# A checkerboard in place of a triangle: which blocks of a symmetric factor are stored, and which are transposed when they are summed

## The chip, the cores and the metric

One core of one Trainium2 chip runs the whole program. The metric is the device time of one execution in microseconds (us); lower is better. The engines are named as in the profile: PE is the matrix engine, DVE the vector engine, ACT the scalar engine, POOL the general engine, and SP the engine that here only issues DMA transfers.

## The reference

Four graph layers over 4096 nodes with 128 features, each followed by a residual sum and a layer norm. Only the third, a hyperbolic attention layer, is touched:

```python
local_t = logmap(h[:, None, :], h[None, :, :])
scores = h_t @ att_wl
scores = scores[:, None] + (h_t @ att_wr)[None, :] + att_b[0]
adj_att = jax.nn.sigmoid(scores) * adj
support_t = jnp.einsum('ij,ijd->id', adj_att, local_t)
```

`logmap` of a pair of nodes is a combination of the two nodes' vectors whose weight holds a factor F that depends on the distance of the pair alone, so F is a symmetric 4096 x 4096 matrix. The layer comes down to sums over j of sigmoid(score) x adj x F x (a row of node j), for every node i.

## The kernel before

The nodes are cut into 8 chunks of 512 (`CH`), so F is 8 x 8 blocks of 512 x 512. Two stages of the program bear on the change.

**Factor stage.** It makes one half of F and stores it in DRAM. It runs in 72 turns (`NFP`), each over two tiles of 128 nodes j (a pair `g`) and one chunk `c` of nodes i, in the order of the list `factor_turns`. In a turn PE forms the distances (L737, L738), DVE bounds them (L1582), POOL squares (L513), ACT takes logarithms and exponentials (L1011, L1020, L1021, L1027), DVE adds and multiplies (L1590, L1599), and SP sends the result out (L441, L446). The last turn of a column is half as wide (`is_half`), since half of the diagonal block follows from the other half. During the last 16 turns SP also starts loads for the next stage (the table `early`: rows of the nodes at L419, and the first four factor tiles at L404 or L407), each behind a wait that the buffer it fills is no longer read.

**Stage of the sums.** It runs over 128 tiles, 16 for each chunk c of nodes i; a tile n is the pair `jp` of 128-node tiles against chunk c (`n = 16 c + jp`), and belongs to block (jp // 2, c). If that block is stored, SP loads it as it is: a *direct* tile. If it isn't (`is_lower`), SP loads the mirrored block and PE transposes it: a *transposed* tile. Block (c, c) gives one direct and one transposed pair. Before, blocks on and above the diagonal are stored, so chunk c has 2c + 1 direct tiles, and then 15 - 2c transposed ones: chunk 0 has 15 transposed tiles, chunk 7 has one. In all there are 64 of each.

The steps of tile n get short names here, used from now on:

- X(n), for a transposed tile only: 8 transposes on PE into PSUM (L756).
- W(n): DVE multiplies the sigmoids, which ACT has made (L1048), by the factor (L1628), read from PSUM after X(n) or from the loaded buffer.
- K(n): DVE multiplies the result by the adjacency (L1636).
- S(n): 8 matmuls on PE that add the tile into the sums of the chunk (L776). The profile counts 16 passes for them, two for each fp32 matmul.

Each engine runs its program in order. PE's order is, for each n, X(n + 2) if that tile is transposed, then S(n), which waits for K(n). DVE's order is W(n + 1), then K(n). W(n) of a transposed tile waits for X(n) (`tf_ready`); S(n - 4) must have read the buffer that W(n) writes (`NW` = 4); a factor load waits until the tile four before it has left its buffer (`NFIN` = 4).

Of the kernel before, what the change touches and what calls it, by code (L numbers as in the profile page):

```python
# [78 lines left out]
def gnn_stack(nc, x, adj, beta, W1, b1, W2, b2, W3, b3, hW, hb, att_wl, att_wr, att_b,  # L79
# [4 lines left out]
    NCH = N // CH  # L84
# [11 lines left out]
    with ctx:  # L96
# [48 lines left out]
        def area(start, size, dt=F32):  # L145

            return arena[:, start:start + size] if dt == F32 else arena[:, start:start + size].bitcast(dt)
# [44 lines left out]
        fac = [area((32 + 4 * b) * KW, 4 * KW) for b in range(2)]  # L192
# [43 lines left out]
        def sums3(c, part):  # L236
# [11 lines left out]
        f_blocks = f_d.rearrange("r c -> (r c)").rearrange("(a b h p j x) -> a b h p j x",  # L248
                                                          a=NCH, b=NCH, h=2, p=P, j=KT)
# [29 lines left out]
        NQ = NT // 4  # L279
        NF = NCH * (NCH + 1) // 2  # L280
        NFP = 2 * NF
        factor_turns = [(c, g) for c in range(NCH) for g in range(2 * (c + 1))]

        def is_half(n):

            c, g = factor_turns[n]
            return g == 2 * c + 1

        def stored_before(n):

            return 16 * sum(1 if is_half(i) else 2 for i in range(n % 2, n, 2))

        def turn_part(buf, n):

            return buf[:, 0:CH] if is_half(n) else buf


        def is_lower(n):

            c, jp = n // NP, n % NP  # L300
            return jp // 2 > c or jp == 2 * c + 1

        def lower_before(n):

            return sum(is_lower(i) for i in range(n))
# [13 lines left out]
        def _(sp):  # L319
# [44 lines left out]
            for g in range(NST, NTURN):  # L364
                c, jp = g // NP, g % NP
# [28 lines left out]
            def load_factor(n):  # L394

                c, jp = n // NP, n % NP
                q, half = jp // 2, jp % 2
                k = n - NFIN
                if k >= 0 and is_lower(k):
                    sp.wait_ge(s["tf_ready"], lower_before(k) + 1)  # L400
                elif k >= 0:
                    sp.wait_ge(s["tile_weighed"], k + 1 + NSIG)
                if is_lower(n):
                    sp.dma_start(fin[n % NFIN], f_blocks[c, q, half].rearrange("p j x -> p (j x)"))\  # L404
                        .then_inc(s[f"factor_in{n % NFIN}"], 16)
                else:
                    sp.dma_start(fin[n % NFIN].rearrange("p (h j x) -> p h j x", h=2, j=2),  # L407
                                 f_blocks[q, c][:, :, 2 * half:2 * half + 2, :].rearrange("h p j x -> p h j x"))\
                        .then_inc(s[f"factor_in{n % NFIN}"], 16)
# [3 lines left out]
            last = NFP - NP  # L413

            def load_rows(q, done):

                sp.wait_ge(s["dist_ready"], done)
                rows = slice(NT // 4 * q, NT // 4 * (q + 1))
                sp.dma_start(Th[:, rows, :], h_d.rearrange("p (t f) -> p t f", f=D)[:, rows, :])\  # L419
                    .then_inc(s["rows_in"], 16)  # L420

            def first_factor(k, done):

                sp.wait_ge(s["dist_ready"], done)
                for b in range(2):
                    sp.wait_ge(s[f"factor_stored{b}"], stored_before(6 + b))
                load_factor(k)

            early = {last + 1: lambda: load_rows(0, last + 5), last + 3: lambda: first_factor(0, last + 1),
                     last + 5: lambda: load_rows(1, last + 9), last + 7: lambda: first_factor(1, last + 8),  # L430
                     last + 9: lambda: load_rows(2, last + 13), last + 12: lambda: load_rows(3, NFP),
                     last + 13: lambda: first_factor(2, NFP), last + 14: lambda: first_factor(3, NFP)}
            n = 0
            for c in range(NCH):
                for g in range(2 * (c + 1)):
                    if n in early:
                        early[n]()
                    sp.wait_ge(s["factor_ready"], n + 1)
                    at = slice(2 * (g % 2), 2 * (g % 2) + 2)
                    if is_half(n):  # L440
                        sp.dma_start(f_blocks[g // 2, c, 1][:, at, :],  # L441
                                     turn_part(fac[n % 2], n).rearrange("p (j x) -> p j x", j=2))\
                            .then_inc(s[f"factor_stored{n % 2}"], 16)
                    else:
                        for half in range(2):
                            sp.dma_start(f_blocks[g // 2, c, half][:, at, :],  # L446
                                         fac[n % 2].rearrange("p (j h x) -> p h j x", h=2, j=2)[:, half])\
                                .then_inc(s[f"factor_stored{n % 2}"], 16)
                    n += 1
            for b in range(2):  # L450
                sp.wait_ge(s[f"factor_stored{b}"], stored_before(NFP + b))
            for n in range(NFIN, NCH * NP):
                load_factor(n)
                c = n // NP
# [1362 lines left out]
```

## Time and profile before

| | |
|---|---|
| median of 3 runs | 1586.94 us (1579.95 to 1589.41) |
| profiled execution | 1591.07 us |
| its span in the trace | 1589.2 us |
| PE busy in the span | 1297.4 us (82%) |
| DVE busy | 1227.0 us (77%) |
| ACT busy | 988.6 us (62%) |
| POOL busy | 145.4 us (9%) |

The table is read as an average over stages that have different limits. The trace shows where the stages lie: the factor stage from about 732 to 1020 us, the stage of the sums from 1020.7 to 1346.5 us.

### The profile page before, as it was taken

How to read it: one execution, taken by the hardware profiler on the slowest of the kernel's cores; microseconds unless marked ns; L12 is line 12 of the kernel's file. 1: busy time of each engine (PE TensorE's matmuls, PEld its weight loads, DVE VectorE, ACT ScalarE, POOL GpSimd, SP SyncE). 2: the span in 40 equal slices, each digit the busy share in tenths (PEclk: the TensorE clock that was granted, in tenths of full speed). 3: DMA queues.
4: the chain of work that ended last, by engine and by line, in shares of the span. 5: the costliest groups of instructions: out<-in, count | busy, mean ns of one | idle time of the engine just before them, and what ended most of it. 6: DMA issues, size and time to landing. Idle time of an engine off the chain costs nothing.

```text
span 1589.2 us, 24120 instructions
## 1 busy us (share of the span) xinstructions
PE 1297.4 (82%) x9319; PEld 935.6 (59%) x9319; DVE 1227.0 (77%) x2066; ACT 988.6 (62%) x1542; POOL 145.4 (9%) x91
## 2 busy tenths in 40 slices
PE   6999999999987998517887879699999998007797
PEld 5777777777765444513222222399998887006686
DVE  5787777777772224894888888789899999988994
ACT  6888888888862223453999999855555554532003
POOL 1000000000000000021444444200000000000000
PEclk9999999999996999656789898699999999558899
DMA  6455555554530000102334335666767774100001
GB/s 171 152 164 164 162 161 165 157 168 154 166 116 4 1 1 1 53 1 80 119 126 137 128 133 183 212 201 203 211 212 220 225 226 142 52 6 1 1 1 54
DMA packets 149173, 192.13 MB, mean 121 GB/s; under 512 B 8604, under 2 KB 120132, under 8 KB 148548
## 3 DMA queue, kind: packets, MB, share of 16 engines
q1 hardware_dynamic: 148868, 190.05, 37.8%
q8 instruction: 74, 1.21, 0.3%
q0 software_dynamic: 192, 0.54, 0.1%
q14 instruction: 39, 0.32, 0.1%
HBM read 146.76 MB, written 43.81 MB: 120 GB/s over the span
## 4 chain that ended last, share of the span: by engine, by line
PE 52%; DVE 20%; issue 10%; ACT 9%; POOL 7%; SPq 1%; DMA 0%; DVEq 0%; POOLq 0%; ACTq 0%
PE PS L621 13%; PE PS L594 9%; PE PS L776 8%; POOL arena L513 7%; PE PS L791 6%; PE PS L647 5%; ACT arena L1048 4%; DVE arena L1628 4%; PE PS L756 3%; DVE arena L1165 2%; DVE scal L1146 2%; DVE arena L1146 2%; PE PS L578 2%; PE PS L659 1%; DVE arena L1313 1%
## 5 line engine op out<-in xcount | busy, mean ns | idle before, releaser
L776 PE MATMUL PS<-T,arena 128*128 128x129 f32 x2048 | 259.0, 280 | 25.1 <-DVE arena L1636 25.1
L621 PE MATMUL PS<-A,arena 128*128 128x129 f32 x2048 | 261.9, 281 | 5.2 <-DVE arena L1313 5.1
L776 PEld LDWEIGHTS PS<-T,arena 128*128 128x128 f32 x2048 | 239.8, 192 | 38.3 <-DVE arena L1636 34.7
L1048 ACT ACTIVATE arena<-arena,scal 128x512 f32<-128x512 f32 x256 | 170.7, 715 | 142.2 <-DVE arena L1628 142.1
L621 PEld LDWEIGHTS PS<-A,arena 128*128 128x128 f32 x2048 | 240.3, 193 | 7.7 <-DVE arena L1313 6.0
L737 PE MATMUL PS<-T 128*128 128x512 f32 (+1 forms) x288 | 188.7, 743 | 46.6 <-DVE arena L1582 44.0
L1313 DVE TENSOR_TENSOR arena<-arena,adjT 128x1024 f32<-128x1024 f32 x128 | 156.7, 1225 | 83.0 <-ACT arena L921 82.6
L594 PE MATMUL PS<-T 128*128 128x512 f16 x768 | 187.4, 380 | 0.0
L1303 DVE SCALAR_TENSOR_TENSOR arena<-arena,PS 128x1024 f32<-128x1024 f32 x128 | 156.2, 1221 | 21.3 <-PE PS L594 8.4
L914 ACT ACTIVATE arena<-arena,scal 128x512 f32<-128x512 f32 x256 | 169.2, 710 | 0.0
L921 ACT ACTIVATE arena<-arena,par 128x1024 f32<-128x1024 f32 x128 | 159.0, 1242 | 0.3 <-DVE arena L1303 0.3
L1636 DVE TENSOR_TENSOR arena<-arena,adjT 128x1024 f32<-128x1024 f32 x128 | 155.7, 1217 | 0.0
L513 POOL TENSOR_TENSOR arena<-arena 128x1024 f32<-128x1024 f32 x72 | 129.5, 1798 | 169.3 <-DVE arena L1582 169.3
L791 PE MATMUL PS<-arena,adjT 128*128 128x256 f16 x1024 | 114.2, 276 | 11.2 <-DVE adjT L1711 10.7
L928 ACT CAST adjT<-PS 128x512 uint16<-128x512 f32 x128 | 74.9, 585 | 65.9 <-PE PS L578 65.9
L791 PEld LDWEIGHTS PS<-arena,adjT 128*128 128x128 fp8e4 x1024 | 101.1, 99 | 24.3 <-DVE adjT L1711 11.0
L594 PEld LDWEIGHTS PS<-T 128*128 128x128 f16 x768 | 75.2, 98 | 62.6 <-issue 0.6
L1599 DVE SCALAR_TENSOR_TENSOR arena<-PS,arena 128x1024 f32<-128x1024 f32 x72 | 83.9, 1165 | 33.4 <-ACT PS L1027 31.9
L737 PEld LDWEIGHTS PS<-T 128*128 128x128 f32 x288 | 50.1, 218 | 86.8 <-DVE arena L1582 56.4
L1628 DVE TENSOR_TENSOR arena<-arena,PS 128x1024 f32<-128x1024 f32 x64 | 78.1, 1221 | 25.4 <-PE PS L756 25.4
L647 PE MATMUL PS<-adjT,arena 128*64 128x512 fp8e4 x768 | 92.0, 393 | 4.9 <-DVEq L1446 4.1
L1582 DVE TENSOR_SCALAR arena<-PS 128x1024 f32<-128x1024 f32 x72 | 83.2, 1156 | 13.8 <-PE PS L738 13.8
(183 smaller groups left out, 1616.7 us busy)
## 6 DMA issues: line engine op xcount, KB each, us to landing
arena<-in_adj_dram SPq DMA_DIRECT2D x128, 512.0 KB, 3.7
A<-factor SPq DMA_DIRECT2D x128, 512.0 KB, 4.3
factor<-arena SPq DMA_DIRECT2D x136, 256.0 KB, 2.5
arena<-row_scalar SPq DMA_DIRECT2D x14, 256.0 KB, 4.4
A<-in_x_dram SPq DMA_DIRECT2D x4, 512.0 KB, 6.1
x_spill<-A SPq DMA_DIRECT2D x1, 2048.0 KB, 6.3
h_spill<-A SPq DMA_DIRECT2D x1, 2048.0 KB, 6.3
T<-h_spill SPq DMA_DIRECT2D x4, 512.0 KB, 5.0
```

Source lines behind the costliest of these rows:

```text
L513: pool.tensor_tensor(turn_part(isq[n % NB], n), z, z, ALU.mult).then_inc(s["square_ready"], 1)
L594: last = nc.tensor.matmul(PS[:, 2 * (n % 2) + jj, :], a[:, J * P:(J + 1) * P], b[:, c * CH:(c + 1) * CH], start=(k == 0), stop=(k == 2))
L621: last = nc.tensor.matmul(out_group(c, k), ring[n % NR][:, at:at + P], X1[:, J, :], start=(J == 0 and k in (0, KT - 1)), stop=(J == NT - 1 ...
L647: last = nc.tensor.matmul(PS[side:side + HW, half, :], hs[:, J, :], adjT[:, J, c * CH:(c + 1) * CH], start=(J < 2), stop=(J >= NT - 2))
L737: nc.tensor.matmul(o, T[:, J * P:(J + 1) * P], T[:, start:start + width], start=True, stop=False)
L776: last = nc.tensor.matmul(out2(c)[:, k // 2, k % 2, :], wbuf[n % NW][:, at:at + P], Trow1[:, J, :], start=(J == 0 and k % 2 == 0), stop=(J ...
L791: last = nc.tensor.matmul(PS[:, 2 * (c % 2) + k // 2, (k % 2) * 2 * D:(k % 2 + 1) * 2 * D], adjT[:, J, at:at + P], hs3[:, J, :, :].rearran ...
L914: ins = nc.scalar.activation(ring[n % NR][:, jj * CH:(jj + 1) * CH], lnn_b[c % 2], ACT.Tanh, scale=0.5, bias=S("half_ln")[:, J:J + 1])
L921: nc.scalar.activation(ring[n % NR], ring[n % NR], ACT.Exp, scale=par[:, BETAS:BETAS + 1], bias=par[:, NABS:NABS + 1]).then_inc(s["exp_rea ...
L1048: nc.scalar.activation(sig[n % NSIG][:, jj * CH:(jj + 1) * CH], srow[c % 2], ACT.Sigmoid, bias=S("sc_j")[:, J:J + 1]).then_inc(s["sig_read ...
L1303: V.scalar_tensor_tensor(out=ring[n % NR], in0=ring[n % NR], scalar=1.0, in1=PS[:, 2 * (n % 2):2 * (n % 2) + 2, :].rearrange("p b f -> p ( ...
L1313: V.tensor_tensor(e, e, adjU[:, 2 * jp:2 * jp + 2, c * CH:(c + 1) * CH], ALU.mult)\
```

## The change

The stored half is no longer the triangle. A block (q, c) off the diagonal is stored if q < c and q + c is even, or if q > c and q + c is odd. Of every mirrored pair of blocks still exactly one is stored, and there are still 64 direct and 64 transposed tiles, but now two direct and two transposed tiles follow each other in every chunk: 7 or 9 of 16 are transposed. The factor turns go over the same pairs of chunks in the same order, with the sides swapped where the mirrored block is the stored one; the half-width turns stay at the same places. The table `early` gets other places and other waits, since the last 16 turns now read other parts of the buffers that the loads fill. No instruction is added or taken away.

```diff
--- before.py
+++ after.py
@@ -279,7 +279,17 @@
         NQ = NT // 4
         NF = NCH * (NCH + 1) // 2
         NFP = 2 * NF
-        factor_turns = [(c, g) for c in range(NCH) for g in range(2 * (c + 1))]
+
+        def is_stored(q, c):
+
+            return q == c or (q < c) == ((q + c) % 2 == 0)
+
+        def sides(a, m):
+
+            return (a, m) if is_stored(a, m) else (m, a)
+
+        factor_turns = [(sides(a, m)[1], 2 * sides(a, m)[0] + h)
+                        for m in range(NCH) for a in range(m + 1) for h in range(2)]
 
         def is_half(n):
 
@@ -298,7 +308,7 @@
         def is_lower(n):
 
             c, jp = n // NP, n % NP
-            return jp // 2 > c or jp == 2 * c + 1
+            return not is_stored(jp // 2, c) or jp == 2 * c + 1
 
         def lower_before(n):
 
@@ -426,27 +436,24 @@
                     sp.wait_ge(s[f"factor_stored{b}"], stored_before(6 + b))
                 load_factor(k)
 
-            early = {last + 1: lambda: load_rows(0, last + 5), last + 3: lambda: first_factor(0, last + 1),
-                     last + 5: lambda: load_rows(1, last + 9), last + 7: lambda: first_factor(1, last + 8),
-                     last + 9: lambda: load_rows(2, last + 13), last + 12: lambda: load_rows(3, NFP),
-                     last + 13: lambda: first_factor(2, NFP), last + 14: lambda: first_factor(3, NFP)}
-            n = 0
-            for c in range(NCH):
-                for g in range(2 * (c + 1)):
-                    if n in early:
-                        early[n]()
-                    sp.wait_ge(s["factor_ready"], n + 1)
-                    at = slice(2 * (g % 2), 2 * (g % 2) + 2)
-                    if is_half(n):
-                        sp.dma_start(f_blocks[g // 2, c, 1][:, at, :],
-                                     turn_part(fac[n % 2], n).rearrange("p (j x) -> p j x", j=2))\
+            early = {last + 2: lambda: load_rows(0, last + 6), last + 4: lambda: first_factor(0, last + 6),
+                     last + 6: lambda: load_rows(1, last + 10), last + 8: lambda: first_factor(1, last + 8),
+                     last + 11: lambda: load_rows(2, last + 14), last + 13: lambda: load_rows(3, NFP),
+                     last + 14: lambda: first_factor(2, NFP), last + 15: lambda: first_factor(3, NFP)}
+            for n, (c, g) in enumerate(factor_turns):
+                if n in early:
+                    early[n]()
+                sp.wait_ge(s["factor_ready"], n + 1)
+                at = slice(2 * (g % 2), 2 * (g % 2) + 2)
+                if is_half(n):
+                    sp.dma_start(f_blocks[g // 2, c, 1][:, at, :],
+                                 turn_part(fac[n % 2], n).rearrange("p (j x) -> p j x", j=2))\
+                        .then_inc(s[f"factor_stored{n % 2}"], 16)
+                else:
+                    for half in range(2):
+                        sp.dma_start(f_blocks[g // 2, c, half][:, at, :],
+                                     fac[n % 2].rearrange("p (j h x) -> p h j x", h=2, j=2)[:, half])\
                             .then_inc(s[f"factor_stored{n % 2}"], 16)
-                    else:
-                        for half in range(2):
-                            sp.dma_start(f_blocks[g // 2, c, half][:, at, :],
-                                         fac[n % 2].rearrange("p (j h x) -> p h j x", h=2, j=2)[:, half])\
-                                .then_inc(s[f"factor_stored{n % 2}"], 16)
-                    n += 1
             for b in range(2):
                 sp.wait_ge(s[f"factor_stored{b}"], stored_before(NFP + b))
             for n in range(NFIN, NCH * NP):
```

PE's program in the stage of the sums, at the end of chunk 1 (the row that waits for `o2_copied` is the first of chunk 2): L756 is X, L776 is S, each written as its first instruction with its waits and the seven that follow. Before:

```order
L756 MATMUL PS<-ident,A 128x128 [waits tile_weighed,factor_in3]
L756 MATMUL PS<-ident,A 128x128 x7
L776 MATMUL PS<-T,arena 128x129 [waits c_ready]
L776 MATMUL PS<-T,arena 128x129 x7
L776 MATMUL PS<-T,arena 128x129 [waits c_ready]
L776 MATMUL PS<-T,arena 128x129 x7
L776 MATMUL PS<-T,arena 128x129 [waits c_ready]
L776 MATMUL PS<-T,arena 128x129 x7
L776 MATMUL PS<-T,arena 128x129 [waits c_ready,o2_copied]
L776 MATMUL PS<-T,arena 128x129 x7
```

The same place of the changed kernel, where X is L763 and S is L783:

```order
L783 MATMUL PS<-T,arena 128x129 [waits c_ready]
L783 MATMUL PS<-T,arena 128x129 x7
L763 MATMUL PS<-ident,A 128x128 [waits tile_weighed,factor_in2]
L763 MATMUL PS<-ident,A 128x128 x7
L783 MATMUL PS<-T,arena 128x129 [waits c_ready]
L783 MATMUL PS<-T,arena 128x129 x7
L763 MATMUL PS<-ident,A 128x128 [waits tile_weighed,factor_in3]
L763 MATMUL PS<-ident,A 128x128 x7
L783 MATMUL PS<-T,arena 128x129 [waits c_ready]
L783 MATMUL PS<-T,arena 128x129 x7
L783 MATMUL PS<-T,arena 128x129 [waits c_ready]
L783 MATMUL PS<-T,arena 128x129 x7
```

Before, a run of X and S in turn was followed by a run of S alone; now two X stand between the S of every four tiles, in the order S, X, S, X, S, S.

DVE's program near the same place, W (L1628, L1635 after the change) and K (L1636, L1643): W reads PS for a transposed tile and A for a direct one. Before:

```order
L1628 TENSOR_TENSOR arena<-arena,PS 128x1024 [waits c_used,sig_ready,tf_ready]
L1636 TENSOR_TENSOR arena<-arena,adjT 128x1024 [waits tile_weighed]
L1628 TENSOR_TENSOR arena<-arena,PS 128x1024 [waits c_used,sig_ready,tf_ready]
L1636 TENSOR_TENSOR arena<-arena,adjT 128x1024 [waits tile_weighed]
L1628 TENSOR_TENSOR arena<-arena,A 128x1024 [waits c_used,sig_ready,factor_in0]
L1636 TENSOR_TENSOR arena<-arena,adjT 128x1024 [waits tile_weighed]
L1628 TENSOR_TENSOR arena<-arena,A 128x1024 [waits c_used,sig_ready,factor_in1]
```

And after:

```order
L1635 TENSOR_TENSOR arena<-arena,PS 128x1024 [waits c_used,sig_ready,tf_ready]
L1643 TENSOR_TENSOR arena<-arena,adjT 128x1024 [waits tile_weighed]
L1635 TENSOR_TENSOR arena<-arena,PS 128x1024 [waits c_used,sig_ready,tf_ready]
L1643 TENSOR_TENSOR arena<-arena,adjT 128x1024 [waits tile_weighed]
L1635 TENSOR_TENSOR arena<-arena,A 128x1024 [waits c_used,sig_ready,factor_in2]
L1643 TENSOR_TENSOR arena<-arena,adjT 128x1024 [waits tile_weighed]
L1635 TENSOR_TENSOR arena<-arena,A 128x1024 [waits c_used,sig_ready,factor_in3]
L1643 TENSOR_TENSOR arena<-arena,adjT 128x1024 [waits tile_weighed]
L1635 TENSOR_TENSOR arena<-arena,PS 128x1024 [waits c_used,sig_ready,tf_ready]
```

The number of W that read PSUM is the same, but the two kinds now change places every two tiles; the order of W and K is as it was.

## Rows read from the trace of the kernel before

**Rows 1.** Busy time by stretch: PE, PEld, DVE, ACT, POOL, PEclk, DMA share, GB/s.

```profile
732.00:1008.00 276.00, 231.38 (x430) 63.21 (x431) 230.30 (x208) 256.50 (x277) 126.52 (x70) 0.83 0.39 131
1020.70:1346.50 325.80, 303.01 (x2544) 290.06 (x2544) 296.12 (x256) 174.47 (x271) 0.00 (x0) 0.99 0.66 207
1075.00:1101.00 26.00, 26.00 (x234) 25.90 (x234) 22.86 (x20) 12.48 (x20) 0.00 (x0) 1.00 0.64 203
1312.00:1335.00 23.00, 20.67 (x162) 18.65 (x161) 23.00 (x22) 14.18 (x23) 0.00 (x0) 1.00 0.74 232
```

**Rows 2.** Timeline, transposed tiles: start us, us, engine, line, operation, [idle before <-releaser].

```profile
1037.27 1.04 PE L756 MATMUL PS<-ident,A 128*128 128x128 f32 x8
1038.14 2.00 PE L776 MATMUL PS<-T,arena 128*128 128x129 f32 x16
1038.34 1.22 DVE L1628 TENSOR_TENSOR arena<-arena,PS 128x1024 f32<-128x1024 f32 x1 [0.30 <-PE PS L756]
1039.48 1.22 DVE L1636 TENSOR_TENSOR arena<-arena,adjT 128x1024 f32<-128x1024 f32 x1
...
1039.98 1.04 PE L756 MATMUL PS<-ident,A 128*128 128x128 f32 x8
...
1042.64 1.04 PE L756 MATMUL PS<-ident,A 128*128 128x128 f32 x8
```

**Rows 3.** Timeline, direct tiles of chunk 4.

```profile
1204.86 2.05 PE L776 MATMUL PS<-T,arena 128*128 128x129 f32 x16 [0.22 <-DVE arena L1636]
1205.86 1.22 DVE L1636 TENSOR_TENSOR arena<-arena,adjT 128x1024 f32<-128x1024 f32 x1
...
1206.99 1.22 DVE L1628 TENSOR_TENSOR arena<-arena,A 128x1024 f32<-128x1024 f32 x1
...
1207.13 2.05 PE L776 MATMUL PS<-T,arena 128*128 128x129 f32 x16 [0.22 <-DVE arena L1636]
```

**Rows 4.** Waits in the stage of the sums: us in total, times, longest us.

```profile
DVE arena L1628 <- PE PS L756: 25.4, 62, 2.3
PE PS L776 <- DVE arena L1636: 25.1, 65, 7.5
```

**Rows 5.** Timeline, from direct tiles to transposed ones in chunk 4.

```profile
1209.02 1.04 PE L756 MATMUL PS<-ident,A 128*128 128x128 f32 x8
...
1209.89 1.95 PE L776 MATMUL PS<-T,arena 128*128 128x129 f32 x16
1210.09 1.22 DVE L1628 TENSOR_TENSOR arena<-arena,PS 128x1024 f32<-128x1024 f32 x1 [0.75 <-PE PS L756]
...
1212.75 1.22 DVE L1628 TENSOR_TENSOR arena<-arena,PS 128x1024 f32<-128x1024 f32 x1 [0.31 <-PE PS L756]
```

**Rows 6.** Timeline, the start of the stage and its last sums.

```profile
1012.68 1.97 PE L756 MATMUL PS<-ident,A 128*128 128x128 f32 x8 [3.96 <-DVE arena L1582]
...
1025.80 3.60 PE L776 MATMUL PS<-T,arena 128*128 128x129 f32 x16 [7.46 <-DVE arena L1636]
...
1342.61 3.84 PE L776 MATMUL PS<-T,arena 128*128 128x129 f32 x32 [0.66 <-DVE arena L1636]
```

**Rows 7.** Timeline, SP's transfers between the two stages.

```profile
1011.91 0.41 SPq L404 DMA_DIRECT2D A<-factor  x1
...
1015.77 0.42 SPq L404 DMA_DIRECT2D A<-factor  x1
...
1020.18 0.33 SPq L441 DMA_DIRECT2D factor<-arena  x1
...
1023.49 9.79 SPq L404 DMA_DIRECT2D A<-factor  x5
```

**Rows 8.** DMA issues: engine, count, size of one, median us from issue to landing.

```profile
A<-factor SPq DMA_DIRECT2D x128, 512.0 KB, 4.3
```

**Rows 9.** Timeline, from transposed to direct tiles, chunk 2.

```profile
1107.13 1.05 PE L776 MATMUL PS<-T,arena 128*128 128x129 f32 x7 [0.66 <-DVE arena L1636]
```

## The prediction

> **What bounds the kernel now.** I read the busy time by stretch first, since the page's averages mix stages. The factor stage is ACT's: 256.50 us busy of 276.00, at a mean granted clock of 0.83, which is a mixture of the two levels, 1.2 and 2.4 GHz [rows 1]. The change swaps the sides of some of its blocks, and no instruction there changes its shape, so what can change is the stage of the sums: 325.80 us, with PE busy 303.01 and DVE 296.12, both close to full [rows 1]. An average cannot say which of two such engines sets the end. Two stretches can. Among transposed tiles PE is busy 26.00 of 26.00 us and DVE 22.86; among direct tiles DVE is busy 23.00 of 23.00 and PE 20.67 [rows 1]. So transposed tiles are PE's and direct ones DVE's, each with some slack on the other engine.
>
> The timelines give the step of each kind. Transposed: X starts at 1037.27, 1039.98 and 1042.64, so two tiles take 5.37 us and one 2.685. X(n) starts at 1037.27 and S follows at 1038.14, so X costs 0.87 us and S the other 1.815 [rows 2]. Direct: S starts at 1204.86 and 1207.13, a step of 2.27, and K and W follow each other by 1.13 (1205.86 to 1206.99), so the step is two DVE instructions [rows 3]. 64 tiles of each make 171.8 + 145.3 = 317.1 us. The first S, at 1.2 GHz, took 3.60 instead of 1.82, 1.78 more [rows 6], which gives 318.9. The trace has 320.65, from the first S at 1025.80 to the end of the last at 1342.61 + 3.84 [rows 6]. The 1.8 us between are the changes of kind and the last tile, so the steps account for the stage.
>
> **The promise of the change.** Of four tiles two are now transposed and two direct. PE then has 2 x 2.685 + 2 x 1.815 = 9.00 us of work and DVE 4 x 2.27 = 9.08. If the engines could be kept full, four tiles would take 9.08 us instead of 2 x 2.685 + 2 x 2.27 = 9.91: 0.83 us less, 26.6 us for the 32 groups of four. That is the gain to be had, and the question is whether the order of work lets the slack of one kind be used by the other.
>
> **The step of four tiles, worked out.** Call the tiles d1, d2 (direct), t1, t2 (transposed), and then d3, d4. PE's order is X(t1), S(d1), X(t2), S(d2), S(t1), S(t2), and then the next X(t1). DVE's is W(t1), K(d2), W(t2), K(t1), W(d3), K(t2), W(d4), K(d3). Four distances are needed. From the end of X to the start of W: 0.20 (1038.14 to 1038.34). From W to the next K: 1.14 [rows 2]. From K to the next W: 1.13. From K's start to the S that waits for it: 1.27 (1205.86 to 1207.13) [rows 3]. An S that had to wait takes a little longer until PE goes on: 1.89 (1207.13 to the X at 1209.02) [rows 3, 5]. With the end of X(t1) as 0:
>
> - W(t1) starts at 0.20 and K(d2) at 1.34. PE runs S(d1) to 1.82 and X(t2) to 2.69. S(d2) may start at 1.34 + 1.27 = 2.61, so it starts at 2.69 and ends at 4.50.
> - DVE would be ready for W(t2) at 2.47, but X(t2) ends at 2.69: W(t2) at 2.89, a wait of 0.42. Such a pair stands in the trace already: W at 1210.09 and the next at 1212.75, after a wait of 0.31 [rows 5].
> - K(t1) at 4.03, so S(t1) at 5.30. PE has been free since 4.50 and waits 0.80; it has no X to put in, since the next two tiles are direct. Its order is fixed, so it cannot take the X two groups on.
> - W(d3) at 5.16, K(t2) at 6.30, so S(t2) at 7.57, after another wait of 0.38.
> - X of the next t1 stands behind S(t2): it starts at 7.57 + 1.89 = 9.46 and ends at 10.33. DVE has done W(d4) at 7.43 and K(d3) at 8.57, is free at 9.70, and its next W waits until 10.53: 0.83.
>
> So one step of four takes 10.33 us, against 9.91 now. Both engines lose over a us: each waits for the other in turn, because X comes only two tiles ahead of its S and behind the S of the tile before. The waits of now are long runs of one kind: DVE's 25.4 us for X at 62 places, PE's 25.1 for K at 65 [rows 4]; both become larger, to about 32 x 1.25 = 40 and 32 x 1.18 = 38.
>
> **The sum.** 32 x 10.33 = 330.6, and 1.78 for the slow first S: 332.3 us against 320.65, so 11.7 us more. Where a chunk's diagonal block stands the pattern is two transposed, one direct, one transposed, two direct, with the same number of each; I take the same mean. The unknown here is the 1.89: if S takes 1.82 there too, the step is 10.26 and the sum 9.4. The lower end is nothing lost, which is the step of now.
>
> **What is moved at no cost.** Factor loads: the buffer of tile n is free again four tiles, some 10 us, before it is needed, and a load lands in 4.3 [rows 8]. After X(t1) at 0 its load is in at about 5, and needed at 9.46; if that cover of some 4.5 us were gone, X would wait and the step would grow by the excess. ACT has 174.47 us of work in 325.80 [rows 1]; its sigmoids are made two tiles ahead. Between the stages SP passes its stores and early loads in order. The first factor loads for tiles 2 and 3 were issued at 1011.91 and 1015.77; they now stand one store later, at about 1015.8 and 1019 to 1020 (the last store left at 1020.18) [rows 7]. With 4.3 us to land, tile 3 is in at 1024.5. It is direct now and is read by the fourth W, not before 1025.80 + 1.13, so I take nothing, and 3 us as the upper end. The slow first S keeps its place, since W(0) and K(0) do not change. Nothing between has more than one answer.
>
> The profiled execution was 1591.07 us, 1.87 over its span, and 4.1 over the median of the three runs. The sum made against it gives 1602.8; against the median 1586.94 it gives **1598.6**, which I round to 1598. By 9.4 instead of 11.7 it would be 1596.
>
> **Rivals.** *The slack is used* (0.06). If S, X, W and K ran so far apart that neither engine waited, the step would be 9.08: 26.6 us less, 1560. What speaks for it is the balance of 9.00 and 9.08. Against it, the waits follow from the written order, and those at the changes of kind stand in the trace as I use them [rows 5, 9].
>
> *Nothing to see* (0.10). The two waits of PE overlap differently than I have it, and the step stays between 9.8 and 10.1: minus 3.5 to plus 6 us, about 1588. The change of kind from transposed to direct, where PE waited 0.66 [rows 9], already bears out half of such a step, so I give it little.
>
> *The clock falls in the new waits* (0.08), the one that ends well slower. At the lower level S takes 3.60 and X 1.97 [rows 6], so four tiles would take 4 x 3.60 + 2 x 1.97 = 18.3 us, 8.0 more than 10.33. From 4.2 us beyond my sum the result is over 1% slower, so 5.4 us at the lower level would decide it; a tenth of the stage there, 32 us, would cost 25 us and give 1623. For it: the granted clock was a mean of 0.83 in the factor stage, where PE waits in every turn [rows 1]. Against it: with PE busy 20.67 of 23.00 us it stayed at 1.00 [rows 1], and PE's waits of 1.18 in 10.33 leave 89%, against that row's 90%. The Trainium skill, "TensorE: Matmul & The Clock Gate", Part 4: PE-mode transpose, says that transposes do not bring the full clock on as matmuls do; by that rule X and the waits around it would be idle time to the clock, and this rival would be the likely one. The trace doesn't bear the rule out here: in the stretch of transposed tiles, where X is 0.87 of each 2.685 us, the clock was 1.00 [rows 1, 2].
>
> *A late load* (0.04): 5 us or more beyond the sum, by the early loads or by a queue of SP that waits for a direct tile's W ahead of a transposed tile's load; 1604 or more. Loads at 207 GB/s and a DMA share of 0.66 leave room [rows 1].
>
> **How the numbers follow.** My forecast has 0.72. About 1% of this kernel, 16 us, is what a measurement can tell from no change; that bound lies at 1602.8, 4.8 over my number. I put 0.12 of the 0.72 above it, since the three runs of now spread over 9.5 us. Slower: 0.12 + 0.08 + 0.04 = 0.24. Same: 0.60 + 0.10 = 0.70. Faster: 0.06. The range leaves out the fast rival, most of the clock's, and the ends of the forecast: 1586 to 1608.
>
> **What would show it.** In the profile after: the stage of the sums is about 337 us long instead of 325.8. S starts in a pattern that repeats every 10.3 us, with waits of about 0.8 and 0.4 of PE for K, and about 0.8 and 0.4 of DVE for X in each. PE and DVE are busy for the same sums as now, both near 90% in every chunk, and no stretch has one of them full. The factor stage is as long as before. I am wrong if S's repeat every 9.1 us, if the clock leaves 1.00 between 1030 and 1346, or if DMA is named as what W or X waited for.

## The result, and the profile after

The changed kernel takes 1597.09 us (median of 18 runs, 1589.2 to 1602.09), against 1586.69 us before (18 runs, 1579.8 to 1592.11). The ratio is 1.0064, with a 95% interval of 1.0044 to 1.0085: 10.4 us slower, 0.6%, inside the 1% that I had called no change. The shortest and the longest execution moved as the median did, by 9.4 and 10.0 us. The forecast was 1598.

The profiled execution is one of the shorter ones, 1588.4 us of span, which is less than the 1589.2 shown of before. So the spans must not be compared; the stages must. The view of one line's instructions gives, as its last times before the shapes, where the first and the last start. For S of the changed kernel (L783) and for the last multiplication of each factor turn (L1606):

```profile
L783 PE MATMUL PS<-T,arena x2048: 272/275/552, 1014.5 to 1346.7; 128*128 128x129 f32 x187
```

```profile
L1606 DVE SCALAR_TENSOR_TENSOR arena<-PS,arena x72: 681/1225/1226, 739.2 to 1008.0; 128x1024 f32<-128x1024 f32 x64, 128x512 f32<-128x512 f32 x8
```

And the same two lines of the kernel before (L776, L1599):

```profile
L776 PE MATMUL PS<-T,arena x2048: 272/275/580, 1025.8 to 1346.2; 128*128 128x129 f32 x187
```

```profile
L1599 DVE SCALAR_TENSOR_TENSOR arena<-PS,arena x72: 679/1225/1226, 749.1 to 1019.5; 128x1024 f32<-128x1024 f32 x64, 128x512 f32<-128x512 f32 x8
```

From the start of the first S to the start of the last it is 332.2 us now, against 320.4: 11.8 more. The first S starts 11.3 us earlier, but the first result of the factor stage was already 9.9 us earlier, at 739.2 instead of 749.1; the last section comes to that. From the last multiplication to the first S it is 6.4 us here (6.3 before), so the moved loads of `early` cost nothing there. The timeline of four tiles of chunk 1 shows the new step, from the X of one group to that of the next:

```profile
1067.67 1.04 PE L763 MATMUL PS<-ident,A 128*128 128x128 f32 x8
1068.55 1.95 PE L783 MATMUL PS<-T,arena 128*128 128x129 f32 x16
1068.75 1.22 DVE L1635 TENSOR_TENSOR arena<-arena,PS 128x1024 f32<-128x1024 f32 x1 [0.74 <-PE PS L763]
1069.89 1.22 DVE L1643 TENSOR_TENSOR arena<-arena,adjT 128x1024 f32<-128x1024 f32 x1
...
1070.34 1.04 PE L763 MATMUL PS<-ident,A 128*128 128x128 f32 x8
1071.21 2.00 PE L783 MATMUL PS<-T,arena 128*128 128x129 f32 x16
1071.41 1.22 DVE L1635 TENSOR_TENSOR arena<-arena,PS 128x1024 f32<-128x1024 f32 x1 [0.30 <-PE PS L763]
1072.55 1.22 DVE L1643 TENSOR_TENSOR arena<-arena,adjT 128x1024 f32<-128x1024 f32 x1
...
1073.82 2.05 PE L783 MATMUL PS<-T,arena 128*128 128x129 f32 x16 [0.61 <-DVE arena L1643]
1074.82 1.22 DVE L1643 TENSOR_TENSOR arena<-arena,adjT 128x1024 f32<-128x1024 f32 x1
...
1076.09 2.05 PE L783 MATMUL PS<-T,arena 128*128 128x129 f32 x16 [0.22 <-DVE arena L1643]
...
1077.98 1.04 PE L763 MATMUL PS<-ident,A 128*128 128x128 f32 x8
1078.85 1.39 PE L783 MATMUL PS<-T,arena 128*128 128x129 f32 x11
```

With 1068.55, the end of X(t1), as 0, the times of the prediction can be read off: W(t2) at 2.86, S(t1) at 5.27, S(t2) at 7.54, the next X at 9.43, and the step 10.30. It repeats through the stage: from an S to the one four tiles on it is 10.2 to 10.7 us in the trace, but for the first four tiles, which take 12.8. The pairs of K and S at 1072.55 and 1073.82, and at 1074.82 and 1076.09, are the two places where PE waits for DVE; the two rows with L763 in brackets are where DVE waits for PE. The busy time by stretch, in the columns of [rows 1], for the factor stage, for the stage of the sums, for the same without its start and end, and for 26 us inside it:

```profile
728.00:995.30 267.30, 219.43 (x431) 61.02 (x431) 228.90 (x207) 255.25 (x276) 125.96 (x70) 0.88 0.41 134
1009.30:1346.90 337.60, 304.84 (x2552) 292.22 (x2552) 296.24 (x256) 174.43 (x270) 0.00 (x0) 0.98 0.65 202
1030.00:1346.00 316.00, 289.22 (x2448) 277.14 (x2448) 280.57 (x243) 162.64 (x252) 0.00 (x0) 1.00 0.65 202
1075.00:1101.00 26.00, 24.13 (x206) 23.12 (x206) 23.15 (x21) 13.37 (x21) 0.00 (x0) 1.00 0.66 203
```

The stage is 337.6 us long instead of 325.8, with the work that it had: PE 304.84 us and DVE 296.24, against 303.01 and 296.12. In the same 26 us before, all of them transposed tiles, PE was busy for 26.00. Now no engine is full: PE 24.13, DVE 23.15. From 1030 to 1346 the granted clock was 1.00. The waits of the stage answer to [rows 4]:

```profile
PE PS L783 <- DVE arena L1643: 38.8, 63, 11.2
DVE arena L1635 <- PE PS L763: 37.2, 63, 3.3
```

Both have grown, from 25.1 and 25.4. The longest wait of PE, 11.2 us, is the one for the first S (7.5 before), so without it PE's waits grew from 17.6 to 27.6 us. The first two S run one right after the other:

```profile
1014.46 6.79 PE L783 MATMUL PS<-T,arena 128*128 128x129 f32 x32 [11.24 <-DVE arena L1643]
```

They took 6.79 us together, where two at the full clock take 3.64.

### The profile page after: what moved, and what is told of

Read it like the earlier page. It is cut to its first block, busy times and chain, and to the rows that moved or that the text cites. A ratio compares the mean times of both kernels' runs of the same rounds, so it can differ in the third digit from the quotient of the medians.

```text
span 1588.4 us, 24120 instructions
## 1 busy us (share of the span) xinstructions
PE 1282.3 (81%) x9319; PEld 931.6 (59%) x9319; DVE 1227.2 (77%) x2066; ACT 988.6 (62%) x1542; POOL 145.5 (9%) x91
## 4 chain that ended last, share of the span: by engine, by line
PE 51%; DVE 22%; ACT 10%; issue 10%; POOL 6%; SPq 1%; DMA 0%; DVEq 0%; POOLq 0%; ACTq 0%
PE PS L628 13%; PE PS L601 9%; PE PS L783 8%; PE PS L798 6%; POOL arena L520 6%; PE PS L654 5%; DVE arena L1635 4%; PE PS L763 3%; DVE arena L1643 3%; ACT arena L1055 2%; DVE scal L1153 2%; DVE arena L1153 2%; DVE arena L1172 2%; PE PS L585 2%; PE PS L666 1%
## 5 line engine op out<-in xcount | busy, mean ns | idle before, releaser
L783 PE MATMUL PS<-T,arena 128*128 128x129 f32 x2048 | 260.1, 281 | 38.8 <-DVE arena L1643 38.8
L783 PEld LDWEIGHTS PS<-T,arena 128*128 128x128 f32 x2048 | 241.2, 193 | 51.7 <-DVE arena L1643 36.8
L744 PE MATMUL PS<-T 128*128 128x512 f32 (+1 forms) x288 | 178.7, 706 | 50.0 <-DVE arena L1589 47.2
L1643 DVE TENSOR_TENSOR arena<-arena,adjT 128x1024 f32<-128x1024 f32 x128 | 155.9, 1218 | 0.0
L798 PE MATMUL PS<-arena,adjT 128*128 128x256 f16 x1024 | 113.5, 274 | 11.3 <-DVE adjT L1718 10.7
L1606 DVE SCALAR_TENSOR_TENSOR arena<-PS,arena 128x1024 f32<-128x1024 f32 x72 | 83.9, 1166 | 33.6 <-ACT PS L1034 33.5
L1635 DVE TENSOR_TENSOR arena<-arena,PS 128x1024 f32<-128x1024 f32 x64 | 78.2, 1221 | 37.2 <-PE PS L763 37.2
```

The source lines that it names most:

```text
L744: nc.tensor.matmul(o, T[:, J * P:(J + 1) * P], T[:, start:start + width], start=True, stop=False)
L783: last = nc.tensor.matmul(out2(c)[:, k // 2, k % 2, :], wbuf[n % NW][:, at:at + P], Trow1[:, J, :], start=(J == 0 and k % 2 == 0), stop=(J ...
L798: last = nc.tensor.matmul(PS[:, 2 * (c % 2) + k // 2, (k % 2) * 2 * D:(k % 2 + 1) * 2 * D], adjT[:, J, at:at + P], hs3[:, J, :, :].rearran ...
L1643: V.tensor_tensor(w, w, adjU[:, 2 * jp:2 * jp + 2, c * CH:(c + 1) * CH], ALU.mult)\
```

## The experiments

All but two were timed against the kernel before; the other two ran once, and their trace is read. The compared length is always from the start of the first S to the start of the last, in the kernel's own trace (to the end of the last it is 0.3 us more), since that leaves out what differs between executions elsewhere.

**X three tiles ahead, checkerboard.** The changed kernel with one edit, where PE transposes:

```diff
             mirror(0)
             mirror(1)
+            mirror(2)
...
-                mirror(n + 2)
+                mirror(n + 3)
```

> The changed kernel with X three tiles ahead of its S instead of two: the next X then stands before S(t2), in a wait of PE, and not behind it. By my theory, that the order of X and S makes the step of 10.3 us, DVE becomes the one that is full: four tiles in about 9.08 us, from the first S to the end of the last 32 x 9.08 + 1.8 = 292 to 295 us instead of 332.2, PE's and DVE's waits for each other under 10 us each, and the whole about 28 us (1.7%) faster than before the change. By the rival that the instructions or the transfers themselves are slower when the kinds alternate, the step stays at 10 us or more and the stage above 325.

The ratio to the kernel before is 0.9792 (0.9741 to 0.9844), median 1550.23 us: faster, by 2.1% (1.6 to 2.6%). S, and PE's and DVE's waits for each other in the stage:

```profile
L784 PE MATMUL PS<-T,arena x2048: 272/275/552, 1013.7 to 1305.1; 128*128 128x129 f32 x187
```

```profile
PE PS L784 <- DVE arena L1644: 11.2, 1, 11.2
DVE arena L1636 <- PE PS L763: 1.8, 2, 1.1
```

S runs for 291.4 us, just under the range that I gave and 29.0 us less than before the change; the median gained 36.5, and the other 7.5 lie outside the stage. The 11.2 us are the one wait for the first S; after it the view has no wait of PE for DVE, and DVE waits 1.8 us in all for X. The busy time by stretch says the same:

```profile
1075.00:1101.00 26.00, 26.00 (x233) 25.70 (x232) 26.00 (x24) 15.52 (x25) 0.00 (x0) 1.00 0.66 228
```

PE and DVE are both full now, as the balance of 9.00 and 9.08 us per four tiles had promised. The stage has the same instructions as that of the changed kernel, and is 40.8 us shorter because X stands one S earlier in PE's order.

**X three tiles ahead, triangle.** The same two edits in the kernel before.

> The kernel before, with the triangle, and X three tiles ahead. Among transposed tiles PE is full already and among direct ones DVE, so steps of 2.685 and 2.27 us stay; only the changes of kind can gain, some 1 to 2 us at each of 14. From the first S to the end of the last 305 to 318 us instead of 320.4. If the place of X alone were the gain, without the checkerboard, it would come near the 293 of the other kernel.

The ratio is 0.9841 (0.9801 to 0.988), median 1561.37 us.

```profile
L777 PE MATMUL PS<-T,arena x2048: 272/275/422, 1015.6 to 1319.4; 128*128 128x129 f32 x187
```

S runs for 303.8 us, 16.6 less than before and just under what I expected; the median gained 25.4, so 8.8 of that lie outside the stage. The stage is 12.4 us longer than the checkerboard's with the same X. PE is full where tiles are transposed, DVE not:

```profile
1060.00:1090.00 30.00, 30.00 (x273) 30.00 (x272) 27.22 (x25) 15.16 (x24) 0.00 (x0) 1.00 0.62 211
```

So both parts count. X two ahead, the checkerboard costs 11.8 us; three ahead, it gives 12.4.

**Runs of four.** The changed kernel with another rule for the stored half:

```diff
         def is_stored(q, c):

-            return q == c or (q < c) == ((q + c) % 2 == 0)
+            if q == c:
+                return True
+            above = q // 2 == c // 2 or (q // 2 + c // 2) % 2 == 0
+            return above if q < c else not above
```

> The changed kernel with another rule for the stored half: runs of four transposed and four direct tiles in place of two and two (64 of each as always), X two ahead. By my theory the loss is per change of kind, so with half as many changes the stage falls back most of the way: about 325 us from the first S to the end of the last, against 332.2 of the checkerboard and 320.4 of the triangle, 0.3% slower than before the change. By the rival that alternating as such slows instructions, or that work done sets the time, it stays near 332.

The ratio is 1.0028 (0.9999 to 1.0058), median 1590.27 us: about as forecast, and hardly to be told from the kernel before.

```profile
L786 PE MATMUL PS<-T,arena x2048: 272/275/583, 1024.8 to 1349.9; 128*128 128x129 f32 x187
```

325.1 us: 7.1 less than the checkerboard, 4.7 more than the triangle. The kinds of tile, their number and the look-ahead are as in the changed kernel; which blocks are stored is different, and with it how often the kinds change. Going through the 128 tiles, the kind changes 15 times in the triangle, 35 times here and 71 times in the checkerboard, so each change above the triangle's costs 0.23 us here and 0.21 us there. The loss goes with the changes.

**Half of each load.**

```diff
-                    sp.dma_start(fin[n % NFIN], f_blocks[c, q, half].rearrange("p j x -> p (j x)"))\
+                    sp.dma_start(fin[n % NFIN][:, 0:CH], f_blocks[c, q, half][:, 0:2, :].rearrange("p j x -> p (j x)"))\
...
-                    sp.dma_start(fin[n % NFIN].rearrange("p (h j x) -> p h j x", h=2, j=2),
-                                 f_blocks[q, c][:, :, 2 * half:2 * half + 2, :].rearrange("h p j x -> p h j x"))\
+                    sp.dma_start(fin[n % NFIN][:, 0:CH].rearrange("p (j x) -> p j x", j=2),
+                                 f_blocks[q, c][0][:, 2 * half:2 * half + 2, :])\
```

> The changed kernel with each factor load cut to half of its bytes (256 KB); the other half of the buffer keeps what the tile before left there, so the factor is not the reference's. By my theory transfers are hidden and the stage stays at 332 us within 1, with the same waits. By the rival that late loads make the new waits, the stage is shorter by 5 us or more.

```profile
A<-factor SPq DMA_DIRECT2D x128, 256.0 KB, 2.7
```

```profile
L783 PE MATMUL PS<-T,arena x2048: 272/275/554, 1024.8 to 1356.0; 128*128 128x129 f32 x187
```

```profile
PE PS L783 <- DVE arena L1643: 38.9, 63, 11.2
DVE arena L1635 <- PE PS L763: 36.2, 63, 2.3
```

It took 1601.01 us in its one execution. The loads landed in 2.7 us instead of 4.3, S ran for 331.2 us instead of 332.2, and the waits of PE and DVE stayed within 1 us (38.8 and 37.2 with whole loads). Late loads are not what the step of 10.30 us is made of.

**X four tiles ahead.** The edit of the first experiment with `mirror(3)` and `n + 4`.

> The checkerboard with X four tiles ahead. DVE was without a wait at three ahead (291.4 us from the first S to the end of the last), so by the order theory nothing is left to gain: 291 us at best. Against it, a factor buffer comes free only when the tile four before it has left it, so X four ahead asks for its load just as that load can start, and it lands 4.3 us later: if that decides, PE waits for DMA in each group and the stage is 296 to 305 us, with DMA named as what X waited for.

The ratio is 0.9852 (0.98 to 0.9904), median 1562.81 us, 12.6 us over the median with three ahead. S runs for 292.7 us, less than I expected for late loads, but the waits name them:

```profile
PE PS L763 <- DMA A<-factor: 19.3, 13, 13.8
```

13.8 of the 19.3 us are a single wait, and it stands in front of the whole stage:

```profile
1024.23 1.94 PE L763 MATMUL PS<-ident,A 128*128 128x128 f32 x8 [13.77 <-DMA A<-factor]
```

Four tiles ahead, X of tile 4 stands before the first S in PE's order. Tile 4 is not among the four early loads, so SP starts it only behind the last stores of the factor stage, at 1021.0, and the first S waits with it: it comes at 1026.0, 10.7 us after the last factor product, against 6.4 us with three ahead. Again an instruction is held by one in front of it that it does not need. Most of the rest of the 12.6 us does not come from this edit, as the first and last products of three ahead and of four ahead show:

```profile
L1607 DVE SCALAR_TENSOR_TENSOR arena<-PS,arena x72: 681/1225/1226, 738.5 to 1007.3; 128x1024 f32<-128x1024 f32 x64, 128x512 f32<-128x512 f32 x8
L1608 DVE SCALAR_TENSOR_TENSOR arena<-PS,arena x72: 680/1225/1226, 746.2 to 1015.3; 128x1024 f32<-128x1024 f32 x64, 128x512 f32<-128x512 f32 x8
```

The spans of these two executions are 1546.8 and 1560.9 us, 14.1 apart. 7.7 of that were lost before the first product, ahead of everything that the edit touches; 4.3 by the later first S; and 1.3 from the first S to the last. So four ahead costs some 5.6 us against three.

**X one tile ahead.** With `mirror(0)` alone at the start, and `n + 1`.

> The checkerboard with X one tile ahead of its S, which puts it behind one S more. By the order theory each transposed tile then runs nearly one step after the other, X, W, K, S, and the stage grows far beyond the work on any engine: 440 to 500 us from the first S to the end of the last. If the place of X did not matter, or if the instructions themselves were the cost, it would stay at 332.

```profile
L782 PE MATMUL PS<-T,arena x2048: 272/275/583, 1019.1 to 1555.5; 128*128 128x129 f32 x187
```

It took 1799.34 us in its one execution. S ran for 536.4 us, over the upper end that I gave. The direction is that of the order theory: one S later in PE's order costs 204 us, the lower clock included. The size was too small, and I had left out the clock. The busy time in 100 us of the stage, and one S in it:

```profile
1200.00:1300.00 100.00, 70.10 (x466) 66.88 (x465) 54.68 (x48) 32.00 (x51) 0.00 (x0) 0.84 0.39 124
```

```profile
1216.60 3.62 PE L782 MATMUL PS<-T,arena 128*128 128x129 f32 x16 [2.45 <-DVE arena L1642]
```

PE waits more here, 2.45 us before that S, and the granted clock is 0.84 in the mean, a mixture of 1.2 and 2.4 GHz, where it was 1.00 in the stretches shown of X two and three ahead. The S took 3.62 us, the time of the lower level. So the clock rival of the prediction is seen at work, though not in the changed kernel; how much of the 536.4 us is the clock's was not separated.

## Why the prediction was right

The range held the time, and the number was 1 us off. That close is in part luck, since the executions of one kernel spread over 12 us (1579.8 to 1592.11 before); the stage of the sums is the better test. By its steps:

- **The two kinds of tile.** That PE sets the transposed tiles and DVE the direct ones was the ground of the argument. With X three ahead the triangle still shows PE full and DVE with slack among transposed tiles (30.00 and 27.22 of 30.00 us), and the checkerboard both full.
- **The step of four tiles.** Worked out as 10.33 us, measured as 10.30, and the waits at its four places came where they were put. The step is 0.39 us over the 9.91 of now, and the sum 11.8 us instead of 11.7. That the place of X is the cause is shown by moving it both ways: 291.4 us three ahead, 332.2 two ahead, 536.4 one ahead.
- **The slow first S.** I put 1.78 us for one S at the lower clock. Two were slow, and the first four tiles took 12.8 us instead of 10.3, so the term was 2.5. The groups of four were also not all alike (10.2 to 10.7 us, where I took 10.33 for each). That the sum came out within 0.1 us is closer than its terms, which is luck.
- **The number of changes.** 35 instead of 71, and 7.1 of the 11.8 us of loss gone.
- **DVE's and PE's waits.** DVE's were 37.2 us against a forecast of about 40. PE's 38.8 seems to agree with 38, but 11.2 of it is the wait for the first S, before the steps begin; 27.6 remain. (The 25.1 of now, which I set beside it, has such a wait of 7.5 in it too.) The view counts the wait from the end of the S before as the profile models it, 2.00 us after its start, where PE could go on after 1.82. The row with 0.61 is such a wait; by the step it is 0.80. Some 0.18 us at each of 62 waits is 11 us, an estimate, and with it the steps' share comes to about the 38 of the forecast.
- **The 1.89 us.** S that had waited took 1.89 until the next X: 1076.09 to 1077.98. The term held, and with 1.82 the forecast would have been 1596.
- **Rivals.** The slack was not used: not because it wasn't there, but by the order, as the first experiment shows. The clock stayed at 1.00 from 1030 to 1346, and late loads were no part of it.
- **The factor stage.** I wrote that it would be as long as before. In the profiled execution it was not: its distances ran from 728.3 to 995.2, 266.9 us, against 275.7 (732.4 to 1008.1). That is not the change's doing. The half-load kernel has the same factor stage as the changed one, and its products ran from 749.0 to 1018.4, at the times of before; the triangle with X three ahead has the factor stage of before, and its products ran from 739.5 to 1008.6, at the times of the changed one. What is behind it stands in the last section.

What the forecast could not settle is on which side of 1% a change of this size would be measured; it had 0.24 on slower by over 1%, and the interval ends at 0.85%.

## What to carry to other kernels

When two engines take turns at being the bound, mixing the kinds of work evens out their loads but not their waits: work out one step of the mixed pattern instruction by instruction, with the order in which each engine issues, before counting on the balance. Look for the instruction that stands behind a waiting one though it needs nothing of it; here that was X behind S(t2), and moving it one place turned a stage that was 11.8 us longer into one that was 29.0 us shorter. A look-ahead that suits long runs of one kind need not suit a mixture, so the two are chosen together.

## What the runs showed of the hardware that was not expected

Executions of the same stage differ by the clock that PE has when the factor stage begins, and that is half as large as the effect under study. In the profiled execution of the kernel before, the first distance matmuls ran at 1.2 GHz, with a granted clock of 0.51 in the first 8 us: two of them took 2.08 us, and the first product came at 749.09, 16.7 us after the stage's first matmul. In that of the changed kernel they ran at 2.4 GHz, with a granted clock of 1.00, 1.12 us for two, and the first product came 10.9 us after. The rows of before, then those of after, each with its first 8 us in the columns of [rows 1]:

```profile
732.43 2.08 PE L737 MATMUL PS<-T 128*128 128x512 f32 x2 [2.43 <-DVE A L1576]
...
749.09 1.22 DVE L1599 SCALAR_TENSOR_TENSOR arena<-PS,arena 128x1024 f32<-128x1024 f32 x1 [1.07 <-ACT PS L1027]
...
732.00:740.00 8.00, 7.57 (x11) 2.30 (x11) 1.60 (x2) 0.63 (x1) 1.00 (x1) 0.51 0.00 0
```

```profile
728.30 1.12 PE L744 MATMUL PS<-T 128*128 128x512 f32 x2 [2.43 <-DVE A L1583]
...
739.20 1.23 DVE L1606 SCALAR_TENSOR_TENSOR arena<-PS,arena 128x1024 f32<-128x1024 f32 x1 [1.25 <-ACT PS L1034]
...
728.00:736.00 8.00, 7.70 (x19) 2.63 (x20) 2.58 (x4) 2.54 (x3) 2.89 (x2) 1.00 0.00 0
```

It is 5.8 us for one stage's start, with the same instructions in both. The other traces have 10.9, 15.3 or 16.7 us there. The factor stage of before and that of the changed kernel each came up with its start at either clock. The products of the triangle with X three ahead, and of the half-load kernel:

```profile
L1600 DVE SCALAR_TENSOR_TENSOR arena<-PS,arena x72: 681/1225/1226, 739.5 to 1008.6; 128x1024 f32<-128x1024 f32 x64, 128x512 f32<-128x512 f32 x8
```

```profile
L1606 DVE SCALAR_TENSOR_TENSOR arena<-PS,arena x72: 681/1225/1226, 749.0 to 1018.4; 128x1024 f32<-128x1024 f32 x64, 128x512 f32<-128x512 f32 x8
```

With 4.1 us that the changed kernel's profile was ahead before that stage, 1.5 us less in the rest of the factor stage and 1.3 us less after the last S, this is how a kernel that is 10.4 us slower in the median left a shorter profile. Why the clock is at the one level or the other at that moment was not tried.
